# The end of a recurrence: the loads behind it on another queue, stores and loads in other sizes

## The diff under test

Loads into E of groups 13 and 14 move from SyncE's queue to ScalarE's, after steps 58 and 61 of the recurrence; so do those of the first three steps of the last group, after step 63. SyncE keeps the load of the last step alone, after all stores. A store of a group or a step is one transfer instead of one for each half of the features. The groups with g % 8 of 4 or more are loaded in one transfer of 16 rows instead of two of 8; for that the order of E's rows on the partitions changes, on the host as well.

```diff
-E_SECOND = 32 * 7 + 16 * GROUP
+E_FIRST = 32 * 4 + 16 * 4
+E_SECOND = 32 * 4 + 16 * 3 + 16 * GROUP
+SCALAR_LOADS = {58: 13, 61: 14}
...
+        def load_e(queue, g):
+            landed = e_first if g < 8 else e_second
+            queue.wait_ge(x1_stored[g % 4], 16 * (g // 4 + 1))
+            if g % 8 < 4:
+                for j in range(2):
+                    at = 96 * j + g % 4
+                    queue.dma_start(E[at:at + 29:4, g // 8, :], x1_rows[16 * g + 8 * j:16 * g + 8 * j + 8, :]
+                                    ).then_inc(landed, 16)
+            else:
+                at = 32 + g % 4
+                queue.dma_start(E[at:at + 61:4, g // 8, :], x1_rows[16 * g:16 * g + 16, :]).then_inc(landed, 16)
+
+        def load_e_step(queue, j):
+            t = T - GROUP + j
+            at = 32 + 16 * j + 3
+            queue.wait_ge(last_stored[j], 16)
+            queue.dma_start(E[at:at + 13:4, 1, :], x1_rows[4 * t:4 * t + 4, :]).then_inc(e_second, 16)
...
-            x1_t = x1_rows.rearrange("(t c h) (l b) -> (h l) t c b", c=KC, h=2, b=B)
+            x1_t = x1_rows.rearrange("(n h) (l b) -> (h l) n b", h=2, b=B)
 
             def store_x1(first, count, done):
                 sp.wait_ge(x1_ready, first + count)
-                for c in range(KC):
-                    sp.dma_start(x1_t[:, first:first + count, c, :], X[:, first:first + count, c, :]
-                                 ).then_inc(done, 16)
...
+                sp.dma_start(x1_t[:, KC * first:KC * (first + count), :],
+                             X[:, first:first + count, :, :].rearrange("p t c b -> p (t c) b")).then_inc(done, 16)
...
             for g in range(last):
                 store_x1(GROUP * g, GROUP, x1_stored[g % 4])
-                if g >= 1:
+                if 1 <= g <= 13:
                     if g == 9:
                         sp.wait_ge(w_lo_ready, CHUNKS)
-                    wait_stored(g - 1)
-                    load_e(g - 1, e_first if g <= 8 else e_second)
-            store_x1(GROUP * last, 1, last_stored[0])
-            wait_stored(last - 1)
-            load_e(last - 1, e_second)
-            store_x1(GROUP * last + 1, 1, last_stored[1])
-            store_x1(GROUP * last + 2, 1, last_stored[2])
-            load_e_step(0)
-            load_e_step(1)
-            store_x1(GROUP * last + 3, 1, last_stored[3])
-            load_e_step(2)
-            load_e_step(3)
+                    load_e(sp, g - 1)
+            for j in range(GROUP):
+                store_x1(GROUP * last + j, 1, last_stored[j])
+            load_e_step(sp, GROUP - 1)
...
+                if t in SCALAR_LOADS:
+                    load_e(act, SCALAR_LOADS[t])
+            for j in range(GROUP - 1):
+                load_e_step(act, j)
...
-                    act.wait_ge(x1_stored[g % 4], 32 * (g // 4 + 1))
+                    act.wait_ge(x1_stored[g % 4], 16 * (g // 4 + 1))
...
     q = np.arange(P)
-    group, row = 4 * (q // 32 % 2) + q % 4, 8 * (q // 64) + q // 4 % 8
+    inner = (q >= 32) & (q < 96)
+    group = np.where(inner, 4, 0) + q % 4
+    row = np.where(inner, (q - 32) // 4, np.where(q < 32, q // 4, (q - 64) // 4))
```

More of the change, by code:

```diff
@@ L247, in wait_stored @@
[L247 to L254, removed]
-            last = T // GROUP - 1
[L257 to L261, removed]
+                sp.dma_start(x1_t[:, KC * first:KC * (first + count), :],
+                             X[:, first:first + count, :, :].rearrange("p t c b -> p (t c) b")).then_inc(done, 16)
@@ L350, in _ @@
                                       ).then_inc(x_peak_shared, 1)
-            pool.wait_ge(e_first, 32 * 8)
+            pool.wait_ge(e_first, E_FIRST)
             for g in range(NG):
@@ L438, in _ @@
                 if g < T // GROUP - 1:
-                    act.wait_ge(x1_stored[g % 4], 32 * (g // 4 + 1))
+                    act.wait_ge(x1_stored[g % 4], 16 * (g // 4 + 1))
                 else:
                     for stored_step in last_stored:
-                        act.wait_ge(stored_step, 32)
+                        act.wait_ge(stored_step, 16)
                 x = X[:, GROUP * g:GROUP * (g + 1), :, :].rearrange("p t c b -> p (t c b)")
```

## The program it belongs to

```python
def _L0_cond_ref(x, h0, Wx, Wh, b):
    xW_t = jnp.swapaxes(jnp.einsum('ntd,dh->nth', x, Wx) + b, 0, 1)
    def step(prev_h, xw):
        next_h = jnp.tanh(prev_h @ Wh + xw)
        return (next_h, next_h)
    _, h_t = jax.lax.scan(step, h0, xW_t)
    return jnp.swapaxes(h_t, 0, 1)

def _L1_cond_ref(Efou, y, weight):
    b, img_size, in_f = Efou.shape
    w = weight[:, :, :, 0] * y[:, None, :] / math.sqrt(in_f)
    w = w * jax.lax.rsqrt(jnp.sum(w * w, axis=2, keepdims=True) + 1e-08)
    E = Efou.reshape(b, in_f, img_size)
    return jnp.einsum('boi,bil->bol', w, E).reshape(b, img_size, out_f)

x = x + _L0_cond_ref(x, cond_1024, L0_cond_Wx, L0_cond_Wh, L0_cond_b)
x = x + _L1_cond_ref(x, cond_1024, L1_cond_weight)
x = x + _L2_cond_ref(x, cond_1024, ...)
x = x + _L3_cond_ref(x, cond_1024, ...)
```

## Where the time went without the edit

| | before |
|---|---|
| time, median of 3 runs | 733.86 us (732.12 to 734.25) |
| the profiled execution's time | 734.74 us |
| its span | 732.9 us |
| TensorE busy | 711.2 us (97%) |
| VectorE (DVE) busy | 503.5 us (69%) |
| ScalarE (ACT) busy | 426.9 us (58%) |
| GpSimd (POOL) busy | 385.0 us (53%) |
| the chain that ended last: TensorE, line 716 | 91% |
| the chain: transfers from X to x1_rows | 2% |

### Its profile

The page is one execution under the profiler, slowest core; times in us unless marked ns, Lnnn a source line. Parts: engine busy times, 40 slices in busy tenths (PEclk is TensorE's granted clock), DMA queues, the critical chain, the costliest instruction groups (busy, mean ns, idle before and its releaser), DMA issues.

```text
span 732.9 us, 24968 instructions
## 1 busy us (share of the span) xinstructions
PE 711.2 (97%) x10580; PEld 672.2 (92%) x10580; DVE 503.5 (69%) x1188; ACT 426.9 (58%) x1085; POOL 385.0 (53%) x484
## 2 busy tenths in 40 slices
PE   9999999699899999999999999999999999999996
PEld 9999998244799999999999999999999999999995
DVE  3686642663477777777777777777777777777775
ACT  2336435600366666666666766666666666666663
POOL 1400092000176666666676766767666667667663
PEclk9999999899999999999999999999999999999998
DMA  9964535254301010101010110101010110100010
GB/s 365 393 221 157 158 130 174 88 201 171 116 17 46 24 46 16 47 16 48 22 46 23 39 46 24 46 17 46 17 53 16 46 40 22 46 2 32 2 38 23
DMA packets 44240, 56.40 MB, mean 77 GB/s; under 512 B 2913, under 2 KB 36449, under 8 KB 43105
## 3 DMA queue, kind: packets, MB, share of 16 engines
q1 hardware_dynamic: 43552, 53.75, 20.7%
q10 hardware_dynamic: 576, 1.06, 0.4%
HBM read 29.63 MB, written 25.17 MB: 75 GB/s over the span
## 4 chain that ended last, share of the span: by engine, by line
PE 91%; DVE 3%; ACT 2%; DMA 2%; issue 1%; POOL 0%; SPq 0%; DVEq 0%; POOLq 0%; ACTq 0%
PE bank L716 91%; ACT bank L428 2%; DMA x_rows<-X 2%; DVE h_hi L606 1%; DVE h_lo L633 1%; DVE p_state L606 1%; DMA E<-x_rows 0%; ACT outT L428 0%; POOL x_lo L392 0%; SPq L253 0%; SPq L244 0%; POOL X L385 0%; ACT cT L428 0%; POOL oh L389 0%; DVE E L583 0%
## 5 line engine op out<-in xcount | busy, mean ns | idle before, releaser
L716 PE MATMUL bank<-x_hi,W_hi 128*128 128x128 f16 x1536 | 219.9, 219 | 4.1 <-POOL x_lo L392 2.6
L716 PE MATMUL bank<-x_hi,W_lo 128*128 128x128 f16 x1536 | 219.9, 219 | 0.0
L716 PE MATMUL bank<-h_hi,W_hi 128*128 128x128 f16 x1340 | 186.5, 220 | 0.8
L716 PE MATMUL bank<-h_hi,W_lo 128*128 128x128 f16 x1340 | 186.4, 220 | 0.0
L716 PEld LDWEIGHTS bank<-x_hi,W_hi 128*128 128x128 f16 x1536 | 150.3, 98 | 5.5 <-POOL x_lo L392 3.0
L716 PEld LDWEIGHTS bank<-x_hi,W_lo 128*128 128x128 f16 x1536 | 150.5, 98 | 0.0
L716 PE MATMUL bank<-x_lo,W_hi 128*128 128x128 f16 x1536 | 148.7, 219 | 0.0
L428 ACT ACTIVATE bank<-bank,small,undo_sum 128x128 f32<-128x128 f32 x286 | 106.5, 430 | 69.6 <-PE bank L716 68.7
L716 PEld LDWEIGHTS bank<-h_hi,W_hi 128*128 128x128 f16 x1340 | 131.2, 98 | 3.4 <-DVE h_hi L606 3.4
L716 PE MATMUL bank<-h_lo,W_hi 128*128 128x128 f16 x1340 | 130.0, 219 | 3.5 <-DVE h_lo L633 3.5
L716 PEld LDWEIGHTS bank<-h_hi,W_lo 128*128 128x128 f16 x1340 | 131.6, 98 | 0.0
(11 more groups left out here) (95 smaller groups left out, 1292.8 us busy)
## 6 DMA issues: line engine op xcount, KB each, us to landing
l_rows<-mod SPq DMA_DIRECT2D x32, 256.0 KB, 2.0
L1T<-l_rows SPq DMA_DIRECT2D x64, 128.0 KB, 2.1
x_rows<-X SPq DMA_DIRECT2D x30, 256.0 KB, 3.0
E<-x_rows SPq DMA_DIRECT2D x30, 256.0 KB
out_x<-X SPq DMA_DIRECT2D x15, 512.0 KB, 2.6
X<-in_x SPq DMA_DIRECT2D x3, 2048.0 KB, 26.1
E<-in_w SPq DMA_DIRECT2D x1, 1792.0 KB, 17.4
E<-in_w SPq DMA_DIRECT2D x1, 1536.0 KB, 12.1
```

What stands on the lines that cost most here:

```text
L716: return nc.tensor.matmul(dst, lhsT, rhs, start=start, stop=True, skip_group_check=True)
```

## Timing with the edit

Run time stayed within half a per cent, down by 0.4%.

The changed kernel took 730.69 us (median of 5 runs, 728.97 to 732.49) beside 733.91 us for the kernel before (by then five runs): a ratio of 0.996, 95% interval 0.9941 to 0.9979. That is 3.2 us, where 5.9 were forecast. In a second measurement it took 729.40 us (729.18 to 731.06) beside 733.92: 0.995, interval 0.9938 to 0.9962. The second one is the same kernel, measured again beside the last experiment.

The account below looks back on a forecast made before the run. The prediction took the chain to be the last x1's store and load, then DVE, then TensorE to the end. From 733.9 us, -4.4 - 2.0 + 0.5 = -5.9 gave 728.0 us, range 725.8 to 731.0.

Parts of the forecast that it names:

- the freed issue of the last store: End of the recurrence: with loads on ScalarE's queue, the last x1 store goes out at about 123.75 us, not 128.11.
- the saving reaches the end whole: From 136.05 us TensorE stays the chain to the span's end, so time saved earlier should reach the end nearly whole.
- The term of 4.4 us: End of the recurrence: DVE starts on E about 4.4 us earlier because the last store is issued earlier.
- store, landing, load and landing follow as before: After the last store's earlier issue, its landing and the last load were taken to follow as before.
- 0.5 us allowed for delays: Added time: 0.3 us for ScalarE's delay in the recurrence and 0.2 for the longer issue of a merged store.
- The clock term of 2.0 us: Matmuls after TensorE's idle stretch: five took 4.15 us, about 2.0 more than at full clock; this was to be saved.
- I take it that a third of the idle time does not bring the clock down: TensorE's idle stretch shrinks from 6.5 us to about 2.1, assumed too short to lower the clock.
- the case that the clock falls: After TensorE's shortened idle stretch the clock falls all the same; 730.0 us forecast.
- The allowance for ScalarE: Inside the recurrence: ScalarE's waits for groups 13's and 14's stores and two load issues were allowed 0.3 us of delay.
- The way to the other side: Merged stores land late, holding tanh at groups 13 and 14, and the clock falls: 735.3 us; slower by over 0.3%, 0.04.

Follow-up runs that it names:

- the last experiment: The changed kernel with group 14's load issued by ScalarE after step 62 instead of 61; 731.36 us, ratio 0.9969 to the kernel before.

## Afterwards

### Why the prediction was right in its direction and too large

**The main cause, the freed issue of the last store, was right.** Before the change SyncE issued the last step's store 4.4 us after its data was ready, because that queue first waited for earlier stores and issued their loads. After it, the store goes out at once: 0.01 us after its data, and DVE, whose multiplication of E TensorE waits for, starts at 131.53 us instead of 135.31, 3.78 us earlier. This needs both parts of the change. With the queues changed and the transfers left in two pieces the kernel took 733.34 us beside 734.24, a gain that its interval (0.9974 to 1.0004) does not tell from none: in the traced execution ScalarE then held a tanh of the recurrence back by 2.55 us for the second half of a store and two issues. With the transfers merged and all loads left on SyncE it took 733.13 us, 1.1 less: the last store still went out at 126.64 us. Both together gave 3.2 us in one measurement and 4.5 in another.

**That the saving reaches the end whole was right.** In the profiled executions the 3.78 us of an earlier start and 2.00 us in the matmul block make 5.78, and the spans differ by 5.7.

**The term of 4.4 us came out as 3.8.** The store's wait for its issue went from 4.40 us to 0.01, as forecast. The step that failed is "store, landing, load and landing follow as before". The store did (3.56 us from its issue, before 0.43 for the issue and 3.12 for the landing). The last load did not: 4.38 us in one profile and 4.94 in another, against 3.56. Why it is slower was not isolated. It is not the new order of E's rows alone: with that order it took 3.83 us where the transfers were merged and all loads left on SyncE, and with the old order 4.59 where only the loads were moved. In the traced execution the loss of 0.8 us did little harm, by luck: the last x1 came 0.17 us earlier, which the second profile does not repeat, and 0.5 us allowed for delays did not come.

**The clock term of 2.0 us was right in size and wrong as a certainty.** The step that failed here, and that made the forecast too large, is "I take it that a third of the idle time does not bring the clock down". The idle time was 2.94 and 3.51 us in the two profiles, not 2.1, and behind it the clock stayed at 1.00 in both; with one load issued a step later the idle time was 4.21 us and the clock fell to its 1.2 GHz level, as it did after 4.66 us with the queues alone changed and 5.51 with the transfers alone merged. The price is shown: with the idle stretch of the kernel before filled with repeated matmuls, and no transfer earlier, the clock stayed at 1.00, the 112 matmuls behind it took 48.33 us instead of 50.33, and the kernel took 731.64 us instead of 734.24 (a part of these 2.6 us can be the clock near the end, below). How often it was paid is read from the mean clock alone: five of ten executions of the changed kernel had 0.993 or 0.994 and spans 1.8 us longer than the other five, while all 38 executions of the kernel before that ran beside the experiments had 0.991 to 0.995, and all eleven with filled idle time 0.996 or more. Only two of the ten have a trace, both of the faster kind, so the fall in the slower five is inferred, not seen, and whether their idle stretch was also longer is open. The prediction gave 730.0 us for the case that the clock falls; the first measurement, 730.69, lies near it. The Trainium skill ("TensorE: Matmul & The Clock Gate", section "What's actually happening") says of a kernel's start that the chip's watch over activity is free-running, and that the moment at which the clock rises depends on where in it the first matmul lands. A fall that comes in some executions and not in others is another case, but fits with that; no run here shows the watch itself.

In the first measurement four of five executions were of the slower kind, in the second one of five. The two profiled executions differ by 5.8 us, nearly the forecast; the medians differ by 3.2. Of the 2.6 us between, 1.7 are the changed kernel's median above its profiled execution, in which the clock held behind the idle stretch (728.97 against 730.69), and 0.8 the profiled execution of the kernel before above its own median (734.74 against 733.91).

**The prediction did not speak of the clock near the end.** The last 72 matmuls took 5.83 us in four of the eight traced executions, and 4.21 in the other four; the change does not act there. Both profiled executions paid these 1.62 us, so the 5.8 us are free of them, but the medians need not be: with the idle time filled, the changed kernel took 728.96 us, and its three executions at a mean clock of 1.000 have spans of 725.3 to 726.4, the other three 727.8 to 728.4. How often each kernel paid it is not known.

**The allowance for ScalarE was about right.** 0.3 us were allowed for its wait inside the recurrence; it was nought in one profile and 0.27 us in the other.

**The way to the other side did not come, but its mechanism exists.** It was that merged stores land as late as 5.35 us, which would have made 735.3 us. Group 14's store landed within 3.26 and 3.81 us of its issue. But where group 14's load was issued a step later, 2.49 us ahead of the last store instead of 3.55 and 3.26, the last store did take 5.35 us in the traced execution, and the kernel 731.36 us, 2.0 more than the changed kernel on that chip. The Trainium skill ("DMA: Bandwidth & Descriptors", section "Issuing engines are not separate DMA queues") says that transfers issued by different engines run on the same 16 DMA engines and interleave; this agrees with it.

### What to carry to other kernels

Before a wait at the end of a stage, look at when the last transfer's data was ready and when its issue came: a queue that works in order can hold it behind waits for other transfers, and a second queue is worth that difference, if the engine that owns it has room for the waits and issues. Count an idle stretch of TensorE twice, its length and the clock behind it, and when a change makes it shorter without closing it, give the clock a chance rather than a yes. Filling the stretch with a repeat of the last matmuls shows the clock's share, if it is read on the matmuls right behind the stretch: the whole time can hold another fall of the clock, as it does here near the end.

### What the runs showed of the hardware that was not expected

- One store of 512 KB was issued in 0.36 us; two halves of 256 KB took 0.91. In the profiles of the changed kernel the whole landed 3.26 and 3.81 us after the issue began; the halves, in the kernel before, 3.37 us after the first issue began (116.93 to 120.30), but 5.0 where the loads alone were moved to ScalarE (117.22 to 122.21). Merging saved issue time there, and no landing time that these runs can show.
- A load's issue took ScalarE mostly 0.49 to 0.61 us (single ones 1.12 and 1.20), about what most took SyncE (0.47 to 0.63); an issue can lie beside a running tanh in the timeline, but the waiting ahead of it holds the next one.
- The last store, of 128 KB, took 3.56 us in the changed kernel and 5.35 beside a 512 KB load that was issued on the other queue 2.5 us earlier, one trace of each.
- The clock fell in two places, and near the end of the kernel it did so in some of the traced executions only: the same 72 matmuls took 5.83 us in four traces and 4.21 in four (of the kernel before, the changed one and the variants), after 2.3 us of idle time in either case.
